# A four-layer graph network: one static table of visits in place of a loop per layer

### What does this kernel compute?

```python
h = max(layernorm(x), 0);  x = x + max(concat([h, adj @ h]) @ W.T + b, 0)                  # layer 0
h = max(layernorm(x), 0);  a = (adj + I) * dinv[:, None] * dinv[None, :]                    # layer 1
x = x + unit_rows((a @ h) @ W.T + b)
h = max(layernorm(x), 0);  msg = relu((adj @ h) @ W_msg.T + b_msg); x = x + gru(msg, h)     # layer 2
h = max(layernorm(x), 0)                                                                    # layer 3
z = leaky_relu(d[:, None] * (adj @ (d[:, None] * h)) @ W1 + b1)
S = exp(-sqrt(|z_i - z_j|^2 + 1e-10) / 2), kept at the 4 largest of each row, else 0
A2 = S + adj;  d2 = 1 / sqrt(sum(A2, -1))                                                   # second product
x = x + d2[:, None] * (A2 @ (d2[:, None] * h)) @ W2 + b2
```

### Which lines change?

The loops are replaced by a list of visits made when the program is built (`Plan`); every engine walks this list, and all waits are on constants. A visit brings one unit on chip. Within layer p a block's columns may also feed layer p+1 where the operand rows of that layer exist; its sums go to a second PSUM bank, are stored by `part_out` and added later by `add_out`. Layers go through the blocks forwards and backwards in turn. At the start of a layer, blocks that don't need the newest operand rows fill the time (`FILL`), without sharing. All units of layers 1 to 3 and all shared units are split; unshared units of layer 0 are whole. `A_lo` is written over its ring slot, so a slot is refilled when TensorE has used it. The ring has 10 slots, 6 upper halves are staged, 4 PSUM banks hold sums. The finishing steps are placed by a table of microseconds (`CHAIN`). In the scans TensorE takes the tile straight from `in_b`, without a copy; the order of blocks in them follows layer 3. The last product and the gathers keep their order.

```diff
-SLOTS = 8
-STAGED = 4
+SLOTS = 10
+STAGED = 6
+BANKS = 4
...
+SPLIT_US, WHOLE_US = 1.38, 1.73
+LEAD = {"PE": 0, "ACT": 4, "DVE": 3}
+CHAIN = {
+    0: (("ACT", "move_out", 2.3), ("PE", "natural", 2.5), ("DVE", "degrees", 5.5), ("ACT", "degree_roots", 5.5),
+        ("DVE", "residual", 6.0), ("ACT", "roots", 7.0), ("DVE", "normalise", 7.0), ("PE", "h_transposes", 10.0),
+        ("ACT", "rectify", 10.5), ("PE", "operand", 11.5), ("ACT", "operand_out", 12.0), ("DVE", "operand_rest", 19.0)),
...
+STAGGER = {0: 11.0, 1: 16.0, 2: 14.0, 3: 9.0}
+OWN_US = {0: 2.2, 1: 1.9, 2: 7.9, 3: 1.8}
+FILL = 6
...
+        for p in range(4):
+            order = list(range(NB)) if p % 2 == 0 else list(range(NB))[::-1]
+            newest, early, filled = order[0], 0, 0
+            while p and filled < FILL:
+                b = order[early]
+                early, filled = early + 1, filled + len(left[p, b] - {newest})
+                for kb in sorted(left[p, b] - {newest}):
+                    self.visit(p, b, kb, left, False)
+            for b in order[:early]:
+                if newest in left[p, b]:
+                    self.visit(p, b, newest, left, False)
+                self.finish(p, b)
+            for b in order[early:]:
+                while left[p, b]:
+                    self.visit(p, b, self.next_of(p, b, left), left, p < 3)
+                if (p + 1, b, p) in self.spans:
+                    self.pending.append(Pending(self.us + (12.0 if p == 2 else 0.3), "ACT", p + 1, b, "part_out"))
+                self.finish(p, b)
...
+    def visit(self, p, b, kb, left, may_share):
+        if p and (p, kb) not in self.at_hand:
+            self.place(0.0, flush=True)
+        share = may_share and kb in left[p + 1, b] and self.at_hand.get((p + 1, kb), 1 << 20) <= len(self.visits)
+        feeds = (p, p + 1) if share else (p,)
+        for half in range(HALVES):
+            n = len(self.visits)
+            self.visits.append(Visit(n, b, kb * HALVES + half, feeds, p > 0 or share))
...
-        hold(pool, picks_ready, t + 1)
+        pool.wait_ge(picks_ready, t + 1)
...
+            def load_unit(v):
+                s = v.n % SLOTS
+                if v.n >= SLOTS:
+                    sp.wait_ge(used, v.n - SLOTS + 1)
+                    if v.n - SLOTS < NB * UNITS:
+                        sp.wait_ge(summed, v.n - SLOTS + 1)
+                sp.dma_start(ring[:, s, :, :], at_in[v.b, v.u, :, :, :]).then_inc(at_loaded[s], 16)
...
+            def visit(v):
...
+                for q in v.feeds:
+                    acc, odd = ps[:, PLAN.bank[q, v.b, p], :], 1 if q == 4 else q % 2
+                    first, last = PLAN.spans[q, v.b, p]
                     for k in range(UK):
+                        t = v.u % HALVES * UK + k
+                        start, stop = q > 0 and v.n == first and k == 0, v.n == last and k == UK - 1
+                        if v.split:
+                            hi, lo = A_hi[:, slot_of(v), k, :], A_lo[:, s, k, :]
+                            mm(acc, G_hi[odd][:, kb, t, :], hi, start=start, stop=False)
+                            mm(acc, G_hi[odd][:, kb, t, :], lo, start=False, stop=False)
+                            done = mm(acc, G_lo[odd][:, kb, t, :], hi, start=False, stop=stop)
                         else:
+                            G = G_first if q == 0 else G_last
+                            done = mm(acc, G[:, kb, t, :], ring[:, s, k, :], start=start, stop=stop)
+                done.then_inc(used, 1)
...
+            def upper(v):
+                s = v.n % SLOTS
+                act.wait_ge(at_loaded[s], loaded_value(v.n))
+                if v in STAGED_BEFORE:
+                    act.wait_ge(used, STAGED_BEFORE[v].n + 1)
+                f(A_hi[:, slot_of(v), :, :], ring[:, s, :, :], ACT.Copy).then_inc(upper_ready, 1)
...
+            def add_out(p, b):
+                dve.wait_ge(used, row_end(p, b))
+                dve.wait_ge(moved, PLAN.moved["part_out", p, b])
+                v_.tensor_tensor(sums_of(p, b), sums_of(p, b), ps[:, PLAN.bank[p, b, p], :],
+                                 ALU.add).then_inc(added, 1)
...
+            def pair_columns(t, c):
+                zt = in_b[:, t // TPB, t % TPB * P:(t % TPB + 1) * P]
+                mm(ps[:, bank_of(c), :], zt, in_b[:, c, :], start=True, stop=False)
+                return mm(ps[:, bank_of(c), :], ones3[:, :], sq_aug[:, c, :], start=False, stop=True)
```

More of the change, by code:

```diff
@@ L2 @@
 from concourse import mybir
+from collections import namedtuple
 from contextlib import ExitStack
@@ L34, in add @@
         self.n += 1
-    def value(self):
-        return self.base + self.n
     def settle(self):
[L40 to L110, removed]
+        self.eng.wait_ge(self.sem, self.n)
 def gnn_stack(nc, x_in, at_in, pack_in, scaled_rows, out):
-    fp32, bf16, u32 = mybir.dt.float32, mybir.dt.bfloat16, mybir.dt.uint32
+    fp32, bf16, u32, r32 = mybir.dt.float32, mybir.dt.bfloat16, mybir.dt.uint32, mybir.dt.float32r
     ALU, ACT = mybir.AluOpType, mybir.ActivationFunctionType
@@ L232, in gnn_stack @@
         bias_ready, dve_step = sem("bias_ready"), sem("dve_step")
[L236 to L256, removed]
+        rank = PLAN.rank
+        nth = lambda p, b: NB * p + rank[p, b] + 1
+        nth_h = lambda p, b: NB * (p + 1) + rank[p, b] + 1
+        nth_in = lambda p, b: rank[p, b] + 1
+        in_order = lambda p: sorted(range(NB), key=lambda b: rank[p, b])
+        loaded_value = lambda n: 16 * (n // SLOTS + 1)
+        row_end = lambda p, b: PLAN.spans[p, b, p][1] + 1
+        slot_of = lambda v: PLAN.split_count[v.n] % STAGED
+        seek_blocks = in_order(3)
+        seek = [TPB * b + n for b in seek_blocks for n in range(TPB)]
+        first_hn = (hn, nat)
         first_hT, first_G = (TB, AUX), (GB, AUX + 1)
@@ L265, in load_x, with send @@
                 sp.dma_start(X[:, b, :, :], x_in[:, b, :, :]).then_inc(x_loaded[b], 16)
[L267 to L291, removed]
+            def load_unit(v):
[5 more added lines that the diff above has]
+                sp.dma_start(ring[:, s, :, :], at_in[v.b, v.u, :, :, :]).then_inc(at_loaded[s], 16)
+            def send(b):
+                sp.wait_ge(x_final, b + 1)
+                sp.dma_start(out[b, :, :, :], X[:, b, :, :]).then_inc(out_stored, 16)
             load_x(0)
@@ L295, in _ @@
             load_x(1)
[L296 to L299, removed]
-            sp.dma_start(pack[:, 3 * P:PACK], pack_in[:, 3 * P:PACK]).then_inc(rest_loaded, 16)
[L301 to L318, removed]
+            for v in PLAN.visits[:NB - 2]:
+                load_unit(v)
+                load_x(v.n + 2)
+            for v in PLAN.visits[NB - 2:SLOTS]:
+                load_unit(v)
+            sp.dma_start(pack[:, 3 * P:PACK], pack_in[:, 3 * P:PACK]).then_inc(rest_loaded, 16)
+            for v in PLAN.visits[SLOTS:]:
+                load_unit(v)
+                if v.feeds == (4,) and v.u == UNITS - 1 and v.b >= 2:
+                    send(v.b - 2)
             send(NB - 2)
@@ new lines, in operand_of @@
+            def operand_of(v, q, p):
+                kb = v.u // HALVES
+                if q == 0 and v.split:
+                    pe.wait_ge(firstlo_ready, NB - 1)
+                elif q == 0:
+                    pe.wait_ge(first_ready, kb + 1)
+                elif q < 4:
+                    pe.wait_ge(g_ready, nth_h(q - 1, kb) - NB)
+                elif v.b == 0:
+                    pe.wait_ge(lastlo_ready if v.split else last_ready, NB - kb)
+                else:
+                    pe.wait_ge(lastlo_ready, NB)
@@ new lines, in natural @@
+            def natural(p, b):
+                if p == 0:
+                    degree_sums(b)
+                if p == 2:
+                    pe.wait_ge(u_ready, nth_in(p, b))
+                    if rank[p, b]:
+                        pe.wait_ge(raw_ready, rank[p, b])
+                    src = cand
+                elif p in (0, 4):
+                    pe.wait_ge(moved, PLAN.moved["move_out", p, b])
+                    src = rows_T[:, (b if p == 4 else rank[p, b]) % 2, :]
+                else:
+                    if (p, b) in PLAN.added:
+                        pe.wait_ge(added, PLAN.added[p, b])
+                    else:
+                        pe.wait_ge(moved, PLAN.moved["move_out", p, b])
+                    src = sums_of(p, b)
+                if p == 4:
+                    if b:
+                        pe.wait_ge(x_final, b)
+                elif p == 3 and rank[p, b]:
+                    pe.wait_ge(z2_ready, rank[p, b])
+                elif p == 3:
+                    pe.wait_ge(raw_ready, NB)
+                else:
+                    pe.wait_ge(hTs_ready, nth_h(p, b) - 1)
@@ L528, in pair_columns @@
-            def pair_columns(c, zt):
-                mm(ps[:, pair_bank(c), :], zt, HT[:, c, :], start=True, stop=False)
-                return mm(ps[:, pair_bank(c), :], ones3[:, :], sq_aug[:, c, :], start=False, stop=True)
```

(274 more changed lines are left out.)

881 lines of the change are left out of this document (373 added, 508 removed).

### Where does the old version spend its time?

The page is one execution under the profiler, slowest core; times in us unless marked ns, Lnnn a source line. Parts: engine busy times, 40 slices in busy tenths (PEclk is TensorE's granted clock), DMA queues, the critical chain, the costliest instruction groups (busy, mean ns, idle before and its releaser), DMA issues.

```text
span 1534.6 us, 18912 instructions
## 1 busy us (share of the span) xinstructions
PE 1466.8 (96%) x4982; PEld 841.8 (55%) x4982; DVE 1193.8 (78%) x1644; ACT 797.9 (52%) x1243; POOL 191.1 (12%) x205
## 2 busy tenths in 40 slices
PE   7999999999999999999999999999999999698894
PEld 4555555677776667666766662222222224466662
DVE  7899989878787776677778776888888887576784
ACT  3212223566666666566565644445455545566673
POOL 0000000000000000000000000000000000888886
PEclk9999999999999999999999999999999999899997
DMA  8788888898898677777898990000000006889992
GB/s 306 253 284 273 286 277 290 311 328 329 330 339 333 239 282 281 271 255 272 302 336 324 336 334 24 0 7 7 7 7 7 7 0 223 286 312 331 337 344 95
DMA packets 99515, 351.64 MB, mean 229 GB/s; under 512 B 12704, under 2 KB 12832, under 8 KB 99488
## 3 DMA queue, kind: packets, MB, share of 16 engines
q1 hardware_dynamic: 94752, 340.83, 62.3%
q0 software_dynamic: 4736, 10.49, 2.0%
HBM read 347.08 MB, written 4.19 MB: 229 GB/s over the span
## 4 chain that ended last, share of the span: by engine, by line
PE 81%; POOL 11%; issue 5%; DMA 1%; DVE 1%; ACT 0%; POOLq 0%; SPq 0%; ACTq 0%
PE ps L529 17%; PE ps L354 12%; PE ps L386 11%; POOL landing L1151 10%; PE ps L390 9%; PE ps L392 9%; PE ps L391 8%; PE ps L530 5%; PE ps L448 1%; PE ps L414 1%; PE ps L474 1%; PE ps L475 1%; POOL picks L1148 1%; PE ps L421 1%; PE ps L347 1%
## 5 line engine op out<-in xcount | busy, mean ns | idle before, releaser
L981 DVE TENSOR_TENSOR A_lo<-ring,A_hi 128x1024 fp32r<-128x1024 f32 x411 | 488.6, 1220 | 137.7 <-ACT A_hi L573 125.5
L573 ACT ACTIVATE A_hi<-ring 128x1024 fp32r<-128x1024 f32 x411 | 425.0, 1055 | 151.3 <-PE ps L392 83.9
L390 PE MATMUL ps<-A_hi,G_odd_hi 128*128 128x512 f32 x588 | 268.3, 456 | 36.6 <-DVE A_lo L981 35.7
L392 PE MATMUL ps<-A_hi,G_odd_lo 128*128 128x512 f32 x588 | 235.5, 401 | 0.0
L391 PE MATMUL ps<-A_lo,G_odd_hi 128*128 128x512 f32 x588 | 235.1, 400 | 0.0
L354 PE MATMUL ps<-ring,G_first 128*128 128x512 f32 x428 | 190.7, 592 | 0.0
L1055 DVE MAX8 rows_T<-scores 128x8 f32<-128x4096 f32 x32 | 141.7, 4428 | 57.9 <-ACT scores L573 57.9
L386 PE MATMUL ps<-ring,G_whole 128*128 128x512 f32 x384 | 180.4, 592 | 0.0
L1140 POOL DMA_DIRECT2D scaled_rows<-G_last x8 | 6.2, 780 | 1291.1 <-ACT G_last L573 1291.1
L1151 POOL DMA_INDIRECT landing<-scaled_rows,picks x128 | 159.4, 1246 | 35.0 <-issue 30.7
L390 PEld LDWEIGHTS ps<-A_hi,G_odd_hi 128*128 128x128 f32 x588 | 114.1, 194 | 87.8 <-issue 38.5
(11 more groups left out here) (143 smaller groups left out, 1547.5 us busy)
## 6 DMA issues: line engine op xcount, KB each, us to landing
ring<-adj_t SPq DMA_DIRECT2D x640, 512.0 KB
X<-x_rows SPq DMA_DIRECT2D x8, 256.0 KB, 7.9
scaled_rows<-G_last POOLq DMA_DIRECT2D x8, 256.0 KB, 2.7
landing<-scaled_rows,picks POOLq DMA_INDIRECT x128
out_rows<-X SPq DMA_DIRECT2D x8, 256.0 KB
pack<-packed SPq DMA_DIRECT2D x1, 836.0 KB, 13.7
pack<-packed SPq DMA_DIRECT2D x1, 192.0 KB, 3.3
```

Source lines behind the costliest of these rows:

```text
L390: mm(acc, G_hi[odd][:, m, kk, :], hi, start=begin, stop=False)
L392: last = mm(acc, G_lo[odd][:, m, kk, :], hi, start=False, stop=end)
L573: return nc.scalar.activation(out_ap, in_ap, func, **k)
L981: v.tensor_tensor(A_lo[:, slot, :, :], ring[:, u % SLOTS, :, :], A_hi[:, slot, :, :].bitcast(fp32), ALU.subtract).then_inc(lower_ready, 1)
```

### How fast was the old version?

| | |
|---|---|
| median of 3 executions | 1536.28 us (1534.42 to 1538.24) |
| profiled execution | 1534.6 us (span), time of the same kernel 1536.28 us |
| TensorE busy | 1466.8 us (96%) |
| VectorE busy | 1193.8 us (78%) |
| ScalarE busy | 797.9 us (52%) |
| GpSimd busy | 191.1 us (12%) |
| DMA moved | 351.64 MB, mean 229 GB/s |
| the chain that ended last | TensorE 81%, GpSimd 11%, issue 5% |

### What was expected?

The prediction took TensorE to bound the kernel where the change acts. Its terms summed as 1536 - 42 + 13 + 15 - 10 = 1512 us, lowered to a forecast of 1506 us, with a range of 1470 to 1542.

### Faster or slower?

Change in run time: -1.6%.

The changed kernel takes 1512.76 us (median of 4 executions, 1509.86 to 1515.9) against 1536.29 us before: a ratio of 0.9844, 95% interval 0.9819 to 0.987, 24 us faster. The profiled execution has a span of 1510.7 us, before 1534.6 us.

A forecast was written before the change was run, and what follows sets the result against it.

The forecast's parts named there:

- the same 131 units at 0.32 us each: Layers 0 to 3: units turned from whole to split products shorten TensorE by 31 us in layers 1 to 3, 11 in layer 0.
- loads don't set the end: Transfers in layers 0 to 3: about 400 loads instead of 512 make them lighter, but save TensorE nothing by themselves.
- The loss behind VectorE in layer 3: Layer 3: VectorE's lower halves and other work take 167 us against some 154 of TensorE, 13 us lost.
- The 15 us for the turns between layers: Three turns between layers: each waits for the newest row's chain behind some 17 us of filling, 5 us each.
- The 10 us of gain in scans and gathers: Scans and gathers: static waits instead of register loops may give some 10 us.
- The last step, from a sum of 1512 us to 1506 us: Whole kernel: the summed 1512 us was lowered to 1506 us, as the turns may be better covered than assumed.

### Why was the prediction right, and which of its terms were not?

The main cause of the measured gain is the form of TensorE's products in layers 0 to 3. A unit of the matrix costs TensorE 1.72 us as two fp32 products and 1.36 us as six products of the split form, and the change turns 131 units from the first to the second: 96 in layers 1 to 3, and 35 in layer 0, where 56 are split now and 21 were before (three in each block but the first). That is 131 x 0.354 = 46.4 us; the other matmuls count 3.8 us more than before, so TensorE's work in the layers (its matmuls, each counted from its start to the next one's) falls by 42.6 us, from 894.7 to 852.1. The prediction took the same 131 units at 0.32 us each and said 42 us: the mechanism is right, and that the figure fits to 1 us is luck. Of the 42.6 us, 25 are given back in stalls, the time in which TensorE doesn't advance. Beside the layers, the last stretch with the gathers gives 16 us and the scans take 9; that makes the 24 us.

With a hundred units made whole again and the sharing kept, the kernel took 1527.6 us instead of 1512.8. With the sharing taken away and the split form kept in layers 1 to 3 it took 1534.3 us, and 17 us of that are TensorE's work, from the layer-0 visits that fell back to the fp32 form. With both undone it took 1541.9 us. So without sharing the split form in layers 1 to 3 is worth 7.5 us of the time: 33.3 us less work, 26.5 us more stalls. The form sets what can be gained, and VectorE, which makes the lower halves, how much of it arrives.

- **That loads don't set the end** was right. A sixth of the bytes is gone, yet with all 116 loads back, and 60 lower halves more, the stalls of the layers were 54.8 us against 52.7. Sharing pays here mostly because the shared visits of layer 0 become split; whether layer 0 could be split without sharing wasn't tried.
- **The loss behind VectorE in layer 3**, put at 13 us, came out at 14.5 us more stalls than before, and the cause was the one given: with every second lower half of layers 1 and 3 left out, layer 3's stalls fell from 19.5 to 5.9 us. The sum behind the 13 us doesn't hold, and its closeness is luck. It set 167 us of VectorE's work, with about 100 unshared visits, against 154 us of TensorE's. The layer has 88 such visits, VectorE is busy 147 of its 161 us, and TensorE's work is 141.5 us: by that sum some 6 us would be lost. TensorE thus waits for steps in VectorE's queue although VectorE has 14 us to spare in the layer. The granted clock plays a small part: in two places of the layer, at 791.8 and 832.7 us, it was 0.50 for 3.4 us, which loses at most 1.7 us each time, and in the kernel with the lower halves left out it stayed at full level for the whole layer.
- **The 15 us for the turns between layers** was the wrong step: 5 us at each of three, as TensorE would wait for "the newest row's chain with only some 17 us of filling in front". In the changed kernel's trace no such wait is left. TensorE takes up the newest rows' operand 19, 33 and 34 us after the starts of layers 1, 2 and 3, each time without idle time just before. The stretches from those starts to just behind that point (stretch, length, busy us of TensorE, its weight loads, VectorE, ScalarE and GpSimd, granted clock, DMA share, GB/s) hold 3.5 us of stalls together:

```profile
326.60:346.60 20.00, 20.00 (x102) 16.88 (x101) 17.27 (x34) 15.94 (x22) 0.00 (x0) 1.00 0.84 282
476.90:511.90 35.00, 34.12 (x158) 27.80 (x157) 33.09 (x49) 27.30 (x38) 0.00 (x0) 1.00 0.95 338
743.80:779.80 36.00, 34.65 (x153) 26.43 (x152) 25.72 (x39) 27.17 (x34) 0.00 (x0) 1.00 0.79 280
```

  Outside layer 3 the stalls did rise, by 10.7 us, but not there. In layer 1, 6.1 us are three waits of TensorE for normalised rows (`hn`) of finished blocks, a step that stands in VectorE's queue between the lower halves:

```profile
PE ps L455 <- DVE hn L895: 6.1, 3, 2.9
```

  With every second lower half of layers 1 and 3 left out, the kernel took 1499.4 us; layer 1's stalls fell from 9.9 to 4.7 us, and those of all four layers to 32.3 us, 5 us over the kernel before. So what was lost outside layer 3 belonged, in layer 1, to VectorE's queue; VectorE was busy 137 of that layer's 150 us. The 4.6 us by which layer 2's stalls rose weren't tested.
- **The 10 us of gain in scans and gathers** was near in sum (6.7 us) and wrong in its parts. The steady scans gained nothing, 11.0 us a tile in both kernels. Their start lost 7.4 us, as the newest column became the first of its half instead of the last of all; this is read from the traces and wasn't undone by a run. Another 2 us go at their end, where TensorE now waits for the copy of both halves. The gathers' stretch gained 16 us, 10 to 12 of them from 28 small sums (one element in each partition) that the change took out of GpSimd's queue: with those alone put back the kernel took 1524.5 us, and from the first gather to the last it was 217.7 us instead of 207.6, near the 220.0 of the kernel before. The prediction read the gathers' own price and left the small operations between them unpriced.
- **The last step, from a sum of 1512 us to 1506 us** on the hope that the turns were well covered, had no row behind it. The sum was the better number: 1512.8 us. That it hit to 1 us is luck in part, as the stalls outside layer 3 came 4 us lower than the price of the turns and the gain in scans and gathers 3 us lower than its term.

On the price of the fp32 form, the Trainium skill ("FP8 and Floating Point Precision", section "TensorE Precision Notes") says that a true fp32 product goes through the array four times. An estimate by it from this trace, 4 x 0.227 = 0.91 us, is near the 2 x 0.429 = 0.86 us measured.

### What carries over to other kernels?

Price a change of data flow by what it does to the engine that sets the pace, then ask which other engine the faster pace now asks for more: here a 20% cheaper product needed a lower half every 1.36 us from an engine that takes 1.22 us for it and has other work. Where that engine has no room, little of a cheaper product arrives: 7.5 of 33 us without sharing. When an operation sits on an in-order queue that bounds a stage, even operations on one element per partition have most of their full price: 15.5 us of them cost 10 to 12. When the order of blocks is reversed, look at who reads the newest block first.

### What was not expected of the hardware?

A sum of one element per partition on GpSimd took 0.46 to 0.55 us on average (28 of them 12.9 us before the change, 15.5 us when put back), over a third of a gather's issue of 1.2 us.

The wait at the start of the scans cost more than itself. The granted clock around it in the changed kernel (stretch, length, busy times, and then the clock):

```profile
913.00:917.60 4.60, 0.03 (x1) 0.00 (x0) 4.36 (x8) 0.81 (x1) 0.00 (x0) 0.68 0.00 0
917.60:921.00 3.40, 3.38 (x4) 1.10 (x5) 0.04 (x1) 0.00 (x0) 0.00 (x0) 0.50 0.01 2
921.00:926.00 5.00, 5.00 (x12) 1.19 (x10) 0.00 (x0) 0.97 (x1) 0.00 (x0) 0.95 0.00 0
...
914.70:921.50 6.80, 3.88 (x5) 1.10 (x5) 2.84 (x6) 0.00 (x0) 0.00 (x0) 0.50 0.00 1
```

After 4.6 us without a matmul TensorE came back at 0.50, the 1.2 GHz level, and the first fp32 product took 2.07 us instead of 1.13; by the stretch from 921 us on it was near full clock again. The low stretch lasted 6.8 us here and 10.2 us in the kernel with every second lower half of layers 1 and 3 left out after a wait of the same length, and the first tile of the scans took 2.2 us longer there. The Trainium skill ("TensorE: Matmul & The Clock Gate", section "Why this matters for your kernels") tells to leave no idle gaps between bursts of matmuls, or the clock falls; the trace agrees, with 0.50 behind this wait.
